# First loop of a four-layer graph network: the wide one-hots go to five padded rows of 100, and the one-hots of destinations compare with a broadcast second operand

**Profiler page.** How to read it: one execution, slowest core, us unless ns; L and a number is a source line. 1 busy time by engine, 2 the same in 40 slices (tenths; PEclk the granted TensorE clock), 3 DMA queues, 4 the chain that set the end, 5 groups by cost and what they waited for, 6 DMA issues and landing times.

```text
span 3180.8 us, 54444 instructions
## 1 busy us (share of the span) xinstructions
PE 1999.7 (63%) x11844; PEld 1576.3 (50%) x11845; DVE 2299.2 (72%) x4386; ACT 1198.8 (38%) x2706; POOL 1199.4 (38%) x917
## 2 busy tenths in 40 slices
PE   0367777767774249999887403882388405883978
PEld 0244444444442137777776402771377304772857
DVE  6777777777773347777776588999899498995243
ACT  0266666666663024444343301551155202540101
POOL 5288888888885027777774000000000000000000
PEclk9986676776776669999999755996699757996989
DMA  6155555555556825555554510001000200003001
GB/s 182 22 104 98 97 102 102 101 99 99 99 100 143 170 66 160 157 158 158 155 157 109 138 34 17 24 17 24 16 25 17 46 0 25 25 11 63 0 1 40
DMA packets 231555, 251.35 MB, mean 79 GB/s; under 512 B 24978, under 2 KB 167318, under 8 KB 230004
## 3 DMA queue, kind: packets, MB, share of 16 engines
q1 hardware_dynamic: 136756, 182.94, 20.7%
q0 software_dynamic: 78688, 59.77, 14.1%
q10 hardware_dynamic: 16060, 8.00, 0.9%
HBM read 189.46 MB, written 61.15 MB: 79 GB/s over the span
## 4 chain that ended last, share of the span: by engine, by line
issue 21%; PE 16%; DVE 15%; DMA 5%; ACT 3%; POOL 2%; DVEq 1%; SPq 0%; ACTq 0%; PEldq 0%; POOLq 0%
PE PS L1429 6%; DMA U<-p_d,U 3%; DVE U L1072 3%; DVE U L1078 3%; PE PS L1318 2%; POOL U L485 2%; ACT U L681 2%; PE PS L1327 2%; PE PS L1400 1%; PE PS L1319 1%; PE PS L1345 1%; DVE K L951 1%; ACT K L634 1%; PE PS L1242 1%; DVE U L963 1%
## 5 line engine op out<-in xcount | busy, mean ns | idle before, releaser
L510 POOL DMA_INDIRECT sum_d<-U,index x440 | 731.6, 1663 | 205.6 <-issue 91.8
L1400 PE MATMUL PS<-U 125*125 (+1 forms) x3750 | 517.8, 289 | 95.0 <-DVE U L1078 30.0
L1400 PEld LDWEIGHTS PS<-U 125*125 125x125 f32 x3750 | 457.3, 195 | 155.7 <-issue 123.8
L485 POOL DMA_INDIRECT U<-p_d,U x440 | 418.9, 952 | 277.5 <-DMA p_d<-K 137.7
L681 ACT ACTIVATE U<-U 125x625 f32<-125x625 f32 x375 | 305.6, 817 | 280.1 <-DVE U L1072 280.1
L1277 PE MATMUL PS<-wts,U 128*128 128x129 f32 x880 | 274.0, 403 | 129.3 <-ACT wts L575 113.3
L1072 DVE SCALAR_TENSOR_TENSOR U<-U 125x625 f32<-125x625 f32 x375 | 323.1, 863 | 20.0 <-DMA U<-rows_d 18.9
L592 ACT ACTIVATE U<-PS 125x500 f16<-125x500 f32 x572 | 322.6, 586 | 31.1 <-PE PS L1285 29.4
L1277 PEld LDWEIGHTS PS<-wts,U 128*128 128x128 f32 x880 | 176.7, 248 | 302.7 <-ACT wts L575 300.1
L860 DVE TENSOR_TENSOR K<-K,U 125x500 f16 x572 | 238.6, 417 | 105.0 <-ACT U L592 102.7
L523 POOL PARTITION_ALL_REDUCE scal<-scal x3 | 1.1, 358 | 827.6 <-DVE scal L1028 827.6
(11 more groups left out here) (187 smaller groups left out, 3167.9 us busy)
## 6 DMA issues: line engine op xcount, KB each, us to landing
U<-dl_d SPq DMA_DIRECT2D x88, 320.0 KB, 3.6
U<-src_d SPq DMA_DIRECT2D x88, 320.0 KB, 4.1
K<-dl_d SPq DMA_DIRECT2D x110, 256.0 KB
K<-pen_d SPq DMA_DIRECT2D x110, 256.0 KB
U<-rows_d SPq DMA_DIRECT2D x15, 625.0 KB, 4.0
sum_d<-U,index POOLq DMA_INDIRECT x440, 3.5
U<-p_d,U POOLq DMA_INDIRECT x440
k_d<-K SPq DMA_DIRECT2D x5, 1400.0 KB
```

The lines of the kernel that those rows point to most:

```text
L485: pool.indirect_dma_start(dst, None, rows, bass.IndirectOffsetOnAxis(ap=index, axis=0)).then_inc(sem, 16)
L510: pool.indirect_dma_start(sum_d[t], bass.IndirectOffsetOnAxis(ap=index[:, n:n + 1], axis=0), rows[:, n, 0:D], None, compute_op=ALU.add).th ...
L1400: last = mmul(PS[0:P, 3 + w, 0:D + 1], zs[0:P, i, w * P:(w + 1) * P], rows, start=first, stop=False, skip_group_check=True)
```

**Old kernel.**

| what | before |
|---|---|
| time, median of 3 runs | 3186.59 us (3186.45 to 3188.1) |
| the profiled execution's own time | 3182.64 us |
| its span in the trace | 3180.8 us |
| first and last start of the loop's indirect DMAs (line 510) | 144.4 us, 1022.7 us |
| VectorE busy from 400 to 800 us | 289.46 us of 400 |
| ScalarE, TensorE busy from 400 to 800 us | 254.37 us, 282.45 us |
| GpSimd busy from 400 to 800 us | 338.10 us |
| granted TensorE clock from 400 to 800 us, as a share of full speed | 0.74 |

**Reference program.**

```
h = relu(layernorm(x))
# layer 0: GCN, its src and dst in the roles of rows and cols
neighbor = segment_sum(edge_weight[:, None] * h[dst], src, N)     # 3125 x 128
out = concat([h, neighbor], 1) @ W.T + b
x = x + out / max(norm(out), 1e-12)
...                                                  # layer 1: messages, segment_max; layer 2: GAT
# layer 3: two SAGE convolutions
msg_sum = segment_sum(h[src], dst, N)
cnt = segment_sum(ones, dst, N)
h = agg @ Wl + bl + h @ Wr          # agg = msg_sum / max(cnt, 1)
```

**Patch.** The three buffers of `khot` are laid out as five rows of 100 elements at a pitch of 102. The source `keys` is viewed as five rows of 100 that lie one behind the other, and the matmul reads the padded buffer. In `destinations` the comparison with a scalar per partition becomes a comparison of two tensors, the second of which is the same column repeated by a step of zero.

```diff
+KROWS, KROW = 5, W * Q // 5
...
-        khot = take(3, W * Q, dt=f16)
+        khot = [take(KROWS, KROW + 2, dt=f16)[:, :, 0:KROW] for _ in range(3)]
...
-                v_.tensor_scalar(dst_hot[half][0:P], dst_hot[half][0:P], pidx[0:P], None, ALU.is_equal)\
+                v_.tensor_tensor(dst_hot[half][0:P], dst_hot[half][0:P], pidx[0:P].to_broadcast([P, GE]), ALU.is_equal)\
                     .then_inc(sig("dst_hot_ready"), 1)
...
-                v_.tensor_scalar(khot[:, count_slot(j, 2), :], keys[:, :], KEY[:, bass.ds(m, 1)], None, ALU.is_equal)\
+                v_.tensor_scalar(khot[count_slot(j, 2)], keys[:, :].rearrange("p (a b) -> p a b", a=KROWS),
+                                 KEY[:, bass.ds(m, 1)], None, ALU.is_equal)\
                     .then_inc(sig("chot_ready"), 1)
...
-                         khot[:, count_slot(j, 2), :], start=True, stop=True)\
+                         khot[count_slot(j, 2)], start=True, stop=True)\
                         .then_inc(sig("csum_ready"), 1)
```

**Forecast.** The prediction took GpSimd's indirect DMAs to bound the loop. Of 55 us of stretch it expected 60%, about 33 us, to come off, giving 3154 us, with a range of 3130 to 3182 us.

**After the run.** Run time stayed within half a per cent, down by 0.32%.

The change takes the median from 3186.52 us to 3174.66 us (8 runs each): ratio 0.9968, 95% interval 0.9957 to 0.9979, 12 us faster where 33 us were forecast.

A forecast was written before the change was run, and what follows sets the result against it.

The forecast's parts named there:

- VectorE's quick comparisons with a scalar: VectorE in the loop: their two-port mode locks GpSimd out of a shared port, causing most of the 55 us stretch.
- 60% of the 55 us: Whole kernel: expected share of the stretch to come off, about 33 us, some gain being lost to VectorE's smaller slack.
- The bound: GpSimd in the loop: indirect DMAs busy 678.2 us, idle 124.1 us in 0.3 us gaps, fill 200 to 1000 us.
- The size of the prize: GpSimd's 440 indirect DMAs: stretched by about 125 ns on average, 55 us in all, the most there is to win.
- milder miss: VectorE: other two-input comparisons and sums stretch too, or wide one-hots keep their form; only 5 to 10 us off.
- the first half: Trainium skill's rule on the SBUF port: VectorE in a two-port mode locks GpSimd out; no row shows the overlap.
- What VectorE pays: VectorE in the loop: 88 destinations and 572 wide one-hots slower, 50 to 85 us in all, fitting its idle time.

The follow-up runs named there:

- run 367: Not a follow-up run: the words "in one run 367 ns" mean a tensor_scalar of 500 f16 whose output lies in one contiguous stretch, taking 367 ns.

**Why the prediction was wrong.**

The forecast went in four steps: GpSimd's indirect DMAs bind the loop; 55 us of their time is stretch, the time above the 1541 ns that one takes undisturbed; most of the stretch comes from VectorE's quick comparisons with a scalar, which the change makes slower; 60% of the 55 us, 33 us, come off. Measured were 12 us. Below, an indirect DMA is called held when it takes over 1571 ns. VectorE's long instructions in the loop are the two f32 comparisons of 640 elements (destinations, then sources), the narrow one-hots (`slohot`, 750 or 875 f16), the wide one-hots (`khot`, 500 f16) and the sums of counts that are added to K. The wide one-hots and, before the change, the comparison of destinations compare with a scalar; their quick form took 367 and 565 ns, the slow form of the wide one-hots takes 469 ns, and the destinations became a tensor_tensor of 825 ns.

**The bound was right.** The forecast took the loop to be bound by GpSimd's indirect DMAs with 0.3 us between them. With the comparisons of destinations and sources and the narrow one-hots, all with two inputs, reading one of the two from PSUM, the mean of an indirect DMA fell from 1663 ns (before the change) to 1567 ns, 96 ns over 440, or 42 us, and the kernel took 3140.85 us against 3180.22 us, 39 us less.

**The size of the prize was right.** It was put at 55 us; 52.9 us are found in the held DMAs of the trace before, and all but 10.6 us were taken away by that kernel.

**The step that failed is the next one: most of the stretch was put down to VectorE's quick comparisons with a scalar.** No row showed that; only the durations of the two were compared. Of the 52.9 us, 3.3 us stand behind these comparisons and 4.4 us behind none that fits; 45.3 us stand behind tensor_tensor instructions with two inputs in SBUF. The mark is sharp: a held indirect DMA ends 1.41 us after such an instruction does. Moving the second operand of the two f32 comparisons of the changed kernel from SBUF to PSUM, at the same 0.82 us each, took what they held from 38.9 us to nothing.

What ran on VectorE when an indirect DMA started, and for 0.16 us more, tells the same from the other end. Each field has the DMAs that were held, of those that met the instruction ("quick" and "slow" are the forms of a comparison with a scalar):

| VectorE was at | before | after | wide one-hots alone changed | three operands in PSUM |
|---|---|---|---|---|
| sums of counts (two inputs in SBUF) | 98 of 110 | 50 of 54 | 23 of 27 | 64 of 66 |
| sources (two inputs) | 40 of 40 | 17 of 17 | 44 of 45 | 0 of 17, one in PSUM |
| destinations | 14 of 16, quick | 46 of 49, two inputs | 34 of 34, quick | 0 of 32, one in PSUM |
| narrow one-hots (two inputs) | 11 of 11 | 8 of 8 | 3 of 3 | 0 of 47, one in PSUM |
| wide one-hots | 26 of 30, quick | 1 of 148, slow | 5 of 137, slow | 1 of 108, slow |

So the quick comparisons do hold GpSimd, as the forecast had it, but few DMAs met them: 5.2 us of stretch began under one in the kernel before. By either count the change could reach some 5 to 8 us directly, not 33 us.

The change also moved holds to the pair of f32 comparisons, which the forecast did not reckon with: 38.9 us of stretch stood behind the pair after the change, 13.1 us before it. The new two-input form of the destinations, directly ahead of the sources, is only a part of that: with the wide one-hots changed alone 33.3 us stood there, with the destinations changed alone 23.5 us. The forecast had named as its milder miss that two-input comparisons and sums cause the stretch too, with 5 to 10 us off, and gave it too little weight.

The Trainium skill (SBUF — State Buffer, "Who interferes with whom") says both that a VectorE instruction in a two-port mode shuts GpSimd out and that one with two SBUF inputs contends with a GpSimd instruction that reads SBUF. The forecast quoted the first half. The traces agree with both, and the second has the larger share: 45.3 us against at most 7.7 us in the kernel before.

**What VectorE pays was right, and did not matter.** Forecast were +254 ns for a comparison of destinations and +50 to +110 ns for a wide one-hot; measured +260 ns and +102 ns. VectorE's work from 400 to 800 us rose from 289.46 to 319.85 us, and GpSimd's gaps stayed at 0.3 us.

**Where the 12 us come from.** The main cause of the measured gain is the slower form of the wide one-hots. With them changed alone the kernel took 3165.64 us against 3179.33 us (ratio 0.9960); with the comparison of destinations changed alone the ratio was 1.0001; and with wide one-hots padded to two rows, which keep the quick form (366 ns instead of 469 ns), it was 1.0004. With the slow form alone the mean of an indirect DMA is 1640 ns, 23 ns less than before, or 10 us over 440. Most of this is not the forecast's mechanism: what changed is what VectorE is at when an indirect DMA starts, as the table shows. A sum of counts ran then in 110 cases before and in 27 with the wide one-hots changed alone, a wide one-hot in 30 and in 137, and in its slow form it held only 5 of those. So the right direction of the forecast was in part luck.

Two things stay open. Whether the quick form moves VectorE's order against GpSimd by holding it, or only by its pace, was not separated. And the profiled executions of before and after differ by 7.1 us, of which only 1.2 us is stretch, 3.0 us are waits ahead of the loop's last indirect DMAs, and the rest lies ahead of and behind the loop; the one before is 3.9 us below the median of its kernel, and one execution of a kernel does not apportion the 12 us of the medians.

**Why removing holds pays less than their sum.** In the kernel after, the comparisons of destinations and sources held 38.9 us; with their operands in PSUM the ratio to the kernel before was 0.9930 instead of 0.9968, which is only some 12 us less. The narrow one-hots took 27.5 us instead of 5.3 us. Only when these too had an operand in PSUM did the time fall to a ratio of 0.9876.

**What to carry to other kernels.**

Where GpSimd's instructions bound a loop and some are longer than their minimum, look at what ends a fixed time before each of the long ones, and at what runs when they start, and do that before choosing what to slow down. If it is a VectorE instruction with two inputs in SBUF, place one input in PSUM: it kept its duration here and held nothing any more. Change all long ones together, since a hold that is removed moves to the next instruction of the kind.

**What the runs showed of the hardware that was not expected.**

- A tensor_tensor with two SBUF inputs that runs when GpSimd starts to issue an indirect DMA holds it until its own end: the DMA then ends 1.41 us later, and unheld it takes 1541 ns. So an instruction that ends within some 0.13 us of the DMA's start costs it nothing (1541 less 1410 ns). One that starts later does not hold it: with three operands in PSUM, 1 of 94 DMAs was held where a sum of counts started 0.025 to 0.25 us after the DMA, and 64 of 66 where one ran from the DMA's start. With one input in PSUM the same instruction held none (817 and 814 ns long, 0 of 72).
- A tensor_scalar in its quick form holds too (26 of 30 at 500 f16, 14 of 16 at 640 f32, before the change); the slow form of 500 f16 held 1 of 148.
- Back-to-back two-input instructions hold one indirect DMA through several of them: the longest took 3114 ns.
- A tensor_scalar of 500 f16 elements whose output lies in five rows takes 469 ns, in two rows 366 ns and in one run 367 ns. The trace has the source as one run of 500 each time, also where the kernel views it as rows. The Trainium skill (VectorE: DVE Perf Modes, "Mode 2×_2P") asks for outermost dimensions of source and destination that are both even or equal; with a source of one run of 500 the three times agree.
